# Keys for the row maxima summed from key differences in an eight-core attention kernel, with row sums, projections and the reciprocal moved to other periods

**Profiler page.** One profiled execution on the slowest core, in us unless ns is written; L12 is line 12 of the kernel. 1 busy time (PEld: TensorE's weight loads), 2 busy tenths in 40 slices (PEclk: granted clock), 3 DMA queues, 4 the chain that ended last, 5 costly groups with the idle time before them and its releaser, 6 DMA issues.

```text
span 483.8 us, 7719 instructions; the slowest of 8 cores (480.7 to 483.8 us)
## 1 busy us (share of the span) xinstructions
PE 456.0 (94%) x2909; PEld 242.9 (50%) x2909; DVE 285.8 (59%) x545; ACT 255.2 (53%) x384; POOL 317.5 (66%) x187
## 2 busy tenths in 40 slices
PE   3989999999999999999999999999997999978995
PEld 2555454545445454545545445444553463534895
DVE  6775565656556565646566565665469445693433
ACT  4764556555565546555555655645444655422654
POOL 4448777896978699598969979897985936000000
PEclk9999999999999999999999999999999979999998
DMA  3200000201020200104110100100003900000000
GB/s 109 44 13 0 2 13 22 59 3 34 2 44 2 35 24 8 34 2 83 2 34 25 12 24 2 35 2 23 22 2 84 262 4 1 2 0 0 2 1 11
DMA packets 30936, 13.08 MB, mean 27 GB/s; under 512 B 17450, under 2 KB 27828, under 8 KB 30900
## 3 DMA queue, kind: packets, MB, share of 16 engines
q1 hardware_dynamic: 30900, 12.60, 11.6%
HBM read 12.34 MB, written 0.19 MB: 26 GB/s over the span
## 4 chain that ended last, share of the span: by engine, by line
PE 82%; DVE 11%; ACT 3%; issue 1%; DMA 1%; POOL 1%; SPq 0%; DVEq 0%; POOLq 0%
PE pv L410 25%; PE scores L389 15%; PE mx L343 9%; DVE maxima L791 4%; PE misc L321 3%; PE misc L447 3%; DVE stats_half L1041 2%; PE misc L420 2%; PE misc L323 2%; PE scores L395 2%; PE misc L322 2%; PE A_half L1597 2%; PE B_half L1597 1%; PE B_half L1469 1%; DVE y L836 1%
## 5 line engine op out<-in xcount | busy, mean ns | idle before, releaser
L1031 POOL TENSOR_TENSOR key_sum<-key_sum,probs 128x1024 f32<-128x1024 f32 (+1 forms) x96 | 223.0, 2323 | 20.9 <-ACT probs L642 10.3
L791 DVE TENSOR_REDUCE maxima<-mx 128x2 f32<-128x1024 f32 x120 | 146.8, 1223 | 97.1 <-PE mx L343 97.0
L642 ACT ACTIVATE probs<-scores 128x1024 f32<-128x1024 f32 x128 | 124.3, 1023 | 84.6 <-PE scores L389 72.2
L410 PE MATMUL pv<-probs,v 128*64 128x512 f32 x512 | 123.7, 605 | 0.0
L343 PE MATMUL mx<-ka,q_hi 64*128 64x512 f32 x248 | 63.5, 508 | 2.3 <-DVE maxima L791 0.9
L410 PEld LDWEIGHTS pv<-probs,v 128*64 128x64 f32 x512 | 31.1, 136 | 57.4 <-issue 46.1
L389 PE MATMUL scores<-q_hi,kd_hi 64*128 64x512 f32 x256 | 54.0, 417 | 0.0
L389 PE MATMUL scores<-q_lo,kd_hi 64*128 64x512 f32 x256 | 50.7, 390 | 0.0
L389 PE MATMUL scores<-q_hi,kd_lo 64*128 64x512 f32 x256 | 50.6, 389 | 0.0
L343 PEld LDWEIGHTS mx<-ka,q_hi 64*128 64x128 f32 x248 | 23.4, 185 | 43.3 <-DVE maxima L791 23.1
L1031 POOL TENSOR_TENSOR key_sum<-probs 128x1024 f32<-128x1024 f32 (+1 forms) x16 | 36.9, 2308 | 5.5 <-ACT probs L642 5.5
(11 more groups left out here) (341 smaller groups left out, 649.8 us busy)
## 6 DMA issues: line engine op xcount, KB each, us to landing
inv_sum<-inv_sums SPq DMA_DIRECT2D x28, 128.0 KB, 3.2
w_raw<-in_L_ffn_W_dram SPq DMA_DIRECT2D x8, 256.0 KB, 6.3
w<-in_L_ffn_W_dram SPq DMA_DIRECT2D x8, 256.0 KB, 7.0
w_raw<-in_L_attn_W_qkv_dram SPq DMA_DIRECT2D x8, 128.0 KB, 3.2
sum_cols<-row_sum SPq DMA_DIRECT2D x56, 1.0 KB, 1.7
x<-in_L_attn_data_dram SPq DMA_DIRECT2D x4, 128.0 KB, 3.0
probs<-in_L_attn_W_qkv_dram SPq DMA_DIRECT2D x2, 256.0 KB, 5.9
w_out<-in_L_attn_W_out_dram SPq DMA_DIRECT2D x1, 512.0 KB
```

Source lines behind the costliest of these rows:

```text
L410: last = nc.tensor.matmul(pv[HALF[h], :], v[:, kt, cols], probs[:, u % RING, h, :], start=kt == 0, stop=kt == KEY_TILES - 1)
L642: nc.scalar.activation(probs[:, u % RING, :, :], scores[u % 2][:, :, :], ACT.Exp, scale=HD ** -0.5).then_inc(s["exp_done"], 1)
L791: nc.vector.tensor_reduce(maxima[:, i // 2, :, i % 2], mx[:, :, :], X, ALU.max).then_inc(s["mx_free"], 1)
L1031: nc.gpsimd.tensor_tensor(key_sum[half % 2][:, heads, :], old, probs[:, u % RING, heads, :], ALU.add).then_inc(s["keys_added"], 1)
```

**Starting point.**

| | before |
|---|---|
| three runs, us | 483.71, 485.75, 486.02 |
| median, us | 485.75 |
| the profiled execution: its own time, us | 485.83 |
| its span on the slowest core, us | 483.8 |
| spans of the eight cores, us | 480.7 to 483.8 |
| granted TensorE clock, cores | 0.990 to 0.992 |
| TensorE matmuls busy | 456.0 us, 94% of the span |
| VectorE busy | 285.8 us, 59% |
| ScalarE busy | 255.2 us, 53% |
| GpSimd busy | 317.5 us, 66% |
| chain that ended last, by engine | PE 82%, DVE 11%, ACT 3%, POOL 1% |

**Reference program.**

```python
def _L0_attn_ref(data, W_qkv, b_qkv, W_out, b_out):
    qkv = data @ W_qkv + b_qkv                      # then split into q, k, v of 16 heads x 64
    scores = jnp.einsum('nqhd,nkhd->nhqk', q, k)
    attention = jax.nn.softmax(scores / jnp.sqrt(jnp.float32(HD)), axis=3)
    out = jnp.einsum('nhql,nlhd->nqhd', attention, v).reshape(n, l, DIM)
    return out @ W_out + b_out

x = x + _layernorm(_L0_attn_ref(_layernorm(x, axis=-1), ...), axis=-1)
x = x + _layernorm(_L0_ffn_ref(_layernorm(x, axis=-1), ...), axis=-1)     # layer 2: mixture of experts, untouched
x = x + _layernorm(_L1_attn_ref(_layernorm(x, axis=-1), ...), axis=-1)    # layer 3: linear attention, untouched
x = x + _layernorm(_L1_ffn_ref(_layernorm(x, axis=-1), ...), axis=-1)     # layer 4: mixture of experts, untouched
```

**Modification.** The projection `ka` is left out for stages 1 to 7 (14 matmuls and 14 copies of ScalarE); the maxima's keys are made by VectorE instead, which adds each block of `kd` in PSUM to the block before it in SBUF, three additions of 128x256 in each stage. The first block of `kd` is the first block of both, so leads and sums share one tensor `keys` of seven blocks. In `places`, the row sums go from late to early in periods 1 and 5, the first key projection goes from period 3 to period 0, the second from early in period 6 to late in period 1, the second query projection from early to late in period 5, and the values from period 4 to period 3. VectorE reads a late `kd` or `q` behind the first maximum of the next period, and takes the reciprocal of the row sums in the period's number 2 of each half, ahead of the second maximum, where it was number 3. GpSimd's part is the same work for stage 0 with one subtraction split in two.

```diff
+def lead_block(k):
+
+    return block((k - 1) % 4)
+
+
+def lead_tile(kt):
+
+    at = lead_block(kt // 2).start + kt % 2 * P
+    return slice(at, at + P)
+
+
+def sum_block(k):
+
+    return block(3 + k)
...
     if p == 0:
-        early = [("ka", st + 1, 0)] if nxt else []
+        early = [("kd", st + 1, 0)] if nxt else []
+        late = [] if st else [("bias_row", 0)]
     elif p == 1:
-        early = [("ka", st + 1, 1)] if nxt else []
-        late = [("sum", 2 * st - 1)] if st else []
+        early = [("sum", 2 * st - 1)] if st else []
+        late = [("kd", st + 1, 1)] if nxt else []
     elif p == 2:
         early = [("q", st + 1, 0)] if nxt else []
-        late = [("proj", 2 * st - 2)] if st else [("bias_row", 0)]
+        late = [("proj", 2 * st - 2)] if st else []
     elif p == 3:
-        early = [("kd", st + 1, 0)] if nxt else []
+        early = [("v", 2 * st)] if st < PAIRS // 2 else []
         late = [("row", 2 * st + 1)]
-    elif p == 4:
-        early = [("v", 2 * st)] if st < PAIRS // 2 else []
     elif p == 5:
-        early = [("q", st + 1, 1)] if nxt else []
-        late = [("sum", 2 * st)] if nxt else [("token_sum", 2 * st)]
+        early = [("sum", 2 * st)] if nxt else []
+        late = [("q", st + 1, 1)] if nxt else [("token_sum", 2 * st)]
     elif p == 6:
-        early = [("kd", st + 1, 1)] if nxt else []
         if not nxt:
             second = [("token_proj", 2 * st)]
         late = [("proj", 2 * st - 1)] if st else [("bias_wide", 0)]
...
+        q_hi, q_lo, kd_lo = ([sb(f"{name}{b}", [P, TOKENS], F32R) for b in range(2)]
+                             for name in ("q_hi", "q_lo", "kd_lo"))
+        keys = [sb(f"keys{b}", [P, KEY_BLOCKS * OWN], F32R) for b in range(2)]
+        first_keys = sb("first_keys", [P, TOKENS], F32R)
...
-                    last = nc.tensor.matmul(out[:, h, :], q_hi[st % 2][HALF[h], tok], ka[st % 2][HALF[h], C[kc]],
-                                            start=True, stop=True)
+                    of = (first_keys[HALF[h], C[kc]] if st == 0 else
+                          keys[st % 2][HALF[h], sum_block(2 * kc).start:sum_block(2 * kc + 1).stop])
+                    last = nc.tensor.matmul(out[:, h, :], q_hi[st % 2][HALF[h], tok], of, start=True, stop=True)
...
                 if i == 0 and half > 1:
                     taken(("q", st, c))
-                    taken(("ka", st, 1))
+                    pe.wait_ge(s["misc_free"], in_misc[("kd", st, 1)] + 1)
                 wait(pe, s["mx_free"], in_mx[name])
                 max_pair(mx, half, i // 2, i % 2).then_inc(s["mx_full"], 1)
...
-                elif what == "ka":
+                else:
                     pe.wait_ge(s["w_split"], name[1] + 1)
-                    project_hi(take(name), name[1], name[2]).then_inc(s["misc_full"], 1)
-                else:
                     project_qk(take(name), what, name[2]).then_inc(s["misc_full"], 1)
...
                 if c == 0:
-                    nc.scalar.activation(kd_hi[st % 2][:, 0:WIDE], ps[:, 0:WIDE], ACT.Identity, bias=b_qk[:, st, 1:2])
-                    last = nc.scalar.copy(kd_hi[st % 2][:, WIDE:BANK], ps[:, WIDE:BANK])
+                    nc.scalar.activation(keys[st % 2][:, lead_block(0)], ps[:, 0:WIDE], ACT.Identity,
+                                         bias=b_qk[:, st, 1:2])
+                    last = nc.scalar.copy(keys[st % 2][:, lead_block(1)], ps[:, WIDE:BANK])
                 else:
-                    last = nc.scalar.copy(kd_hi[st % 2][:, C[1]], ps[:, :])
+                    last = nc.scalar.copy(keys[st % 2][:, lead_block(2).start:lead_block(3).stop], ps[:, :])
                 last.then_inc(s["k_lead"], 1)
...
             def rest_k(name):
                 _, st, c = name
-                hi, lo = kd_hi[st % 2], kd_lo[st % 2]
+                of, lo = keys[st % 2], kd_lo[st % 2]
                 dve.wait_ge(s["k_lead"], 2 * st + c + 1)
                 if c == 0:
                     nc.vector.scalar_tensor_tensor(out=lo[:, 0:WIDE], in0=misc[:, 0:WIDE], scalar=b_qk[:, st, 1:2],
-                                                   in1=hi[:, 0:WIDE].bitcast(F32), op0=ALU.add, op1=ALU.subtract)
-                    last = nc.vector.tensor_tensor(lo[:, WIDE:BANK], misc[:, WIDE:BANK], hi[:, WIDE:BANK].bitcast(F32),
-                                                   ALU.subtract)
+                                                   in1=of[:, lead_block(0)].bitcast(F32), op0=ALU.add, op1=ALU.subtract)
+                    nc.vector.tensor_tensor(lo[:, WIDE:BANK], misc[:, WIDE:BANK], of[:, lead_block(1)].bitcast(F32),
+                                            ALU.subtract)
+                    last = add_key_block(st, 1)
                 else:
-                    last = nc.vector.tensor_tensor(lo[:, C[1]], misc[:, :], hi[:, C[1]].bitcast(F32), ALU.subtract)
+                    nc.vector.tensor_tensor(lo[:, C[1]], misc[:, :],
+                                            of[:, lead_block(2).start:lead_block(3).stop].bitcast(F32), ALU.subtract)
+                    add_key_block(st, 2).then_inc(s["key_block_added"], 1)
+                    dve.wait_ge(s["key_block_added"], st)
+                    last = add_key_block(st, 3)
                 last.then_inc(s["misc_free"], 1)
+
+            def add_key_block(st, k):
+
+                of = keys[st % 2]
+                return nc.vector.tensor_tensor(of[:, sum_block(k)], misc[:, (k % 2) * WIDE:(k % 2 + 1) * WIDE],
+                                               of[:, sum_block(k - 1)].bitcast(F32), ALU.add)
...
+            behind_first = []
             for n, (first, second, early, late) in enumerate(every):
-                for name in first:
+                for name in first + behind_first:
                     fetch(name)
-                if n % UNIT_PERIODS == 3 and 7 <= n < 7 + UNIT_PERIODS * NORMAL:
-                    invert((n - 7) // UNIT_PERIODS)
+                if n % UNIT_PERIODS == 2 and 6 <= n < 6 + UNIT_PERIODS * NORMAL:
+                    invert((n - 6) // UNIT_PERIODS)
                 for name in second:
                     fetch(name)
                 if n % PERIODS == 7 and n // PERIODS + 2 <= LAST:
                     split_weights(n // PERIODS + 2)
-                for name in early + late:
+                behind_first = [name for name in late if name[0] in ("kd", "q")]
+                for name in early + [name for name in late if name not in behind_first]:
                     fetch(name)
                 if n == PAIRS * PERIODS - 1:
                     first_stats()
@@ -988,11 +1024,24 @@
                 nc.gpsimd.tensor_tensor(wv_lo[:, C[c]], wv_raw[:, C[c]], wv_hi[:, C[c]].bitcast(F32), ALU.subtract
```

More of the change, by code:

```diff
@@ L55, with block @@
 HC = H1 // P
+KEY_BLOCKS = 7
+def block(n):
+    return slice(n * OWN, (n + 1) * OWN)
+def lead_block(k):
[5 more added lines that the diff above has]
+    return block(3 + k)
 class Buffers:
@@ L171, in attention @@
         xT_hi, xT_lo = sb("xT_hi", [P, CHAIN_FROM + TOKENS], F32R), sb("xT_lo", [P, CHAIN_FROM + TOKENS], F32R)
-        q_hi, q_lo, kd_hi, kd_lo, ka = ([sb(f"{name}{b}", [P, TOKENS], F32R) for b in range(2)]
-                                        for name in ("q_hi", "q_lo", "kd_hi", "kd_lo", "ka"))
+        q_hi, q_lo, kd_lo = ([sb(f"{name}{b}", [P, TOKENS], F32R) for b in range(2)]
+                             for name in ("q_hi", "q_lo", "kd_lo"))
+        keys = [sb(f"keys{b}", [P, KEY_BLOCKS * OWN], F32R) for b in range(2)]
+        first_keys = sb("first_keys", [P, TOKENS], F32R)
         v = sb("v", [P, KEY_TILES, HEADS * HD])
@@ L386, in score @@
                 restart = kt < 2
-                for part, (keys, queries) in enumerate(((kd_hi, q_hi), (kd_hi, q_lo), (kd_lo, q_hi))):
+                lead, rest = keys[b][:, lead_tile(kt)], kd_lo[b][:, tok]
+                for part, (k_part, queries) in enumerate(((lead, q_hi), (lead, q_lo), (rest, q_hi))):
                     for h in range(2):
-                        last = nc.tensor.matmul(out[:, h, :], keys[b][HALF[h], tok], queries[b][HALF[h], C[c]],
+                        last = nc.tensor.matmul(out[:, h, :], k_part[HALF[h], :], queries[b][HALF[h], C[c]],
                                                 start=restart and part == 0, stop=not restart and part == 2,
@@ L597, in keys_for_maxima @@
             def keys_for_maxima(ps, st, kc):
-                return nc.scalar.activation(ka[st % 2][:, C[kc]], ps[:, :], ACT.Identity, bias=b_qk[:, st, 1:2])
+                return nc.scalar.activation(first_keys[:, C[kc]], ps[:, :], ACT.Identity, bias=b_qk[:, st, 1:2])
             def lead_q(name):
@@ L656, in fetch @@
                     lead_k(name)
-                elif what == "ka":
-                    keys_for_maxima(got(name), name[1], name[2]).then_inc(s["misc_free"], 1)
                 elif what == "v":
@@ L989, in rest_v_weights, with rest_q, rest_k @@
                                         ).then_inc(s["wv_split"], 1)
```

(27 more changed lines are left out.)

**Effect.** Run time stayed within half a per cent, up by 0.37%.

| | before | after |
|---|---|---|
| median of 9 runs each, us | 485.75 | 487.45 |
| lowest to highest, us | 483.71 to 486.15 | 485.98 to 487.74 |
| ratio after / before | | 1.0037, 95% interval 1.0024 to 1.0050 |
| the profiled execution: its own time, us | 485.83 | 487.45 |
| its span on the slowest core, us | 483.8 | 485.6 |

The kernel is 0.37% slower; the forecast was 488.0 us with a range of 483.5 to 490.5 us.

A forecast was written before the change was run, and what follows sets the result against it. TensorE was taken to set the attention's pace: 485.75 us, less 6.0 for 14 removed projections, plus 8.4 for seven standstills in period 2, gave 488.1 us; predicted 488.0 us, range 483.5 to 490.5 us.

The forecast's parts named there:

- The forecast's mechanism: Period 2: VectorE reads the second key projection behind the first maximum, freeing the misc bank too late for the query projection.
- TensorE sets the pace: Attention: TensorE matmuls busy 94% of the span, 82% of the chain of waits, so changes there reach the end almost whole.
- 14 projections of 0.43 us go, 6.0 us: TensorE: each removed projection held the engine 0.43 us, until the weighing behind it; 14 of them give 6.0 us.
- TensorE stands still 1.2 us in period 2, seven times, 8.4 us: Period 2: first query projection wants the misc bank at 214.29 us, free near 215.4 us; about 1.2 us, seven times.
- near 215.4: Period 2: time in us when the misc bank is free, after reduction, subtraction, two additions and a little wait between additions.
- the other items only change places and cost TensorE the same: TensorE's items other than the removed projections: they are only moved, with no change in their cost.
- the late query projection of period 5 does no harm: Period 5 into 6: no standstill of TensorE follows, as period 6 has no early item any more.
- the strongest way to a faster kernel: TensorE: additions overlap slack, or small waits vanish and the stall halves; about 482 us; faster by over 0.5% had chance 0.18.

The follow-up runs named there:

- both moves: Kernel after, with first query projection moved to period 3, values to period 4, bias row back to period 2: first to last scores 323.36 to 323.56 us; expected total not measured.

**Why the prediction was right, and where steps of it missed.**

The measured outcome is 0.37% slower, 487.45 us after 485.75. Its main cause is that TensorE stands still for VectorE in period 2 of seven of the eight stages, about 1.0 us each time (a stage is one pair of heads, in eight periods): the second key projection is now read behind the first maximum of the next period, with two more additions of VectorE on the same PSUM bank, and the query projection cannot start before that. This takes back all of the 5.5 us that the left-out projections give. With only the query projection moved from period 2 to period 3, and every addition still in place, that wait fell from 6.9 us to 0.0 and the kernel took 481.55 us. The forecast's mechanism was this one; that 488.0 us came so near to 487.45 us is in part luck, as two of its sizes were off and terms of stage 0 were missing.

- That TensorE sets the pace, so that its gains and losses reach the end almost whole: right inside the attention. With 0.33 us more of VectorE's work in front of the bank's release, each of the seven standstills grew by 0.31 to 0.35 us and no other period changed; the medians followed, 2.0 us for 2.3. That the period lengths on a core that kept its clock add up to +1.64 us and the medians differ by 1.7 is partly chance: between the slowest cores of the two profiled executions the attention grew by 3.1 us, and what lies behind it became 1.7 us shorter.
- That 14 projections of 0.43 us go, 6.0 us: the size of one was right, the count was one too high. In the kernel before, the projection in period 0 of stage 0 was followed by a wait of 0.90 us for VectorE's maximum and hid in it. With the projections alone left out of the kernel before, that period did not change, the other thirteen were 0.43 us shorter, 5.5 us in sum, and the kernel took 480.11 us, 0.9884 (0.9863 to 0.9905) of before.
- That TensorE stands still 1.2 us in period 2, seven times, 8.4 us: the mechanism was right, the size was too high. It was 1.0 us, 6.9 us in all. The excess is not in the durations that the forecast added up, but in its rounding. In the trace of the kernel before, the reduction ends at 213.80 us and the query projection starts at 214.29 us; 213.80 + 0.69 for the subtraction + 2 x 0.41 for the additions is 215.31 us, 1.02 us too late. The forecast wrote "near 215.4", which would be 1.1 us, and then 1.2. The plain sum came out right because two effects that it left out cancel. In the trace after the change an instruction of VectorE that nothing holds starts about 0.08 us before the one in front of it ends: the reduction from 217.03 us lasts 1.23 us, to 218.26, and the subtraction starts at 218.17. Against that, TensorE starts 0.15 us after the additions end (218.76 + 0.87 = 219.63, and 219.78 us). Where work is added, the distance of two starts counts: with one more addition of 0.41 us put in, each standstill grew by 0.33 us, and the kernel took 489.49 us. The Trainium skill, in "VectorE: DVE Perf Modes", section "The TRN2 errata — SBUF-src ops pay a fixed extra latency per instruction", gives an fp32 addition of two tensors (N + 151) / 0.96 ns, 691 ns for 512 elements and, worked out as an estimate, 424 ns for 256; the trace has 0.68 and 0.41 us, so it agrees for durations. The Trainium skill says in the section "The DRAIN you can't avoid" of the same page, "VectorE: DVE Perf Modes", that a next instruction which nothing holds starts earlier; the trace agrees, with 0.33 us from start to start.
- That the other items only change places and cost TensorE the same: this step failed, in stage 0. The output bias's row of 16 matmuls went from late in period 2 to late in period 0. There is no weighing of values in period 0 of stage 0 to cover the bank's release, so the row stands bare behind the key projection and waits 2.10 us. Putting the row back alone took 3.51 us from period 0, gave 1.84 to period 2 and 0.88 to period 1, where the key projection's reading on VectorE now delays a maximum: 0.74 us net, with 486.62 us measured. A small part went the other way: the first key projection costs 0.99 us in period 3 and 0.91 us in period 0, 0.08 us in each stage.
- On three of the eight cores the same row cost 1.5 us more. After the 2.10 us without a matmul they were granted 0.59 to 0.67 of the full clock over 4 us, the others 1.00, and the 16 matmuls took 3.38 to 3.53 us instead of 1.91. These three were the last to end, at 485.4 to 485.6 us. The forecast had no such term. It bears on the median, as the slowest core had a lower mean clock (0.986 to 0.989) in all nine executions; how much of the 1.7 us it makes was not measured by itself, since the time behind the last scores differs from core to core as well, 121.6 to 124.1 us before the change and 121.0 to 122.8 us after it.
- That the late query projection of period 5 does no harm: right. Period 5 changed by 0.03 us at most, and period 6 only lost the item that left it.
- That the earlier reciprocals and row sums might take small waits away from TensorE, the strongest way to a faster kernel: they took nothing from TensorE, whose periods 4 to 7 changed only by the items moved. GpSimd's wait of 32.3 us for the reciprocals went, and its idle time in front of its additions of the exponentials grew by as much, from 20.9 to 53.6 us.

For a core that keeps its clock the sum is -5.5 for the projections, +6.9 for the seven standstills, +0.8 for the bias row and -0.6 for the cheaper place of the key projection, +1.6 us, where the forecast had -6.0 + 8.4 = +2.4. With both standstills taken away, from the first scores to the last the attention took 323.4 us instead of 329.6 before: the whole gain is there once no item waits for the bank.

**What to carry to other kernels.**

Work moved from the busiest engine to one with slack is free only if nothing of the busiest engine waits behind it: find the buffer that the moved work holds (here one PSUM bank for all side items), and compare the time of its release with the time at which the next item wants it. If the release comes later, move that item by one slot before giving up the change. Look by itself at the first round of a pipeline, where the work that hides waits in all other rounds is missing. For what one more short instruction in a chain costs take the distance of two starts (0.33 us here), not its duration (0.41); for the moment of a release add the time until the waiting engine starts (0.15 us here). When two medians of slowest cores agree with a sum from one core, compare the slowest cores part by part before calling it closed.

**What the runs showed of the hardware that was not expected.**

- A standstill of TensorE of 2.10 us, the same on all eight cores, went with a lower granted clock on three of them and not on the other five (0.59 to 0.67 against 1.00 over the 4 us that hold it and most of the row). In the kernel with the extra addition, which keeps the row in period 0, three cores were slower in stage 0 again (45.31 to 45.42 us against 43.76 to 43.81). In the traced execution with the query projection moved and the row left in period 0 none was. In the four traced kernels without this standstill (the kernel before, the row put back, the projections alone left out, both moves) no core's clock fell in stage 0. So in these traces the fall comes only with the standstill, and not each time. The standstills of 1.0 to 1.3 us in period 2 were never followed by one: stages 1 to 6 took the same on all eight cores within 0.1 us.
- The total times point the same way, without traces to show where the clock fell. With the extra addition, the one execution in which all eight cores had a mean clock of 0.992 took 487.15 us, and the other four, with the slowest core at 0.983 to 0.988, took 488.45 to 490.32 us. With the row put back, the slowest core had 0.991 or 0.992 in eight of ten executions.
- The group of 16 bias matmuls ran at 1.91 us at the full clock and at 3.47 us on a core where the granted clock was 0.50, the lower level of 1.2 GHz, a factor of 1.8. The Trainium skill, in "TensorE: Matmul & The Clock Gate", section "Part 1: The HAM clock gate (the "warmup" mystery)", gives this gate two levels, 1.2 and 2.4 GHz; the 0.50 and 1.00 of these stretches agree with that.
- Two instructions of VectorE on the same bank, with no wait between them, overlap by 0.08 us (an addition of 0.41 us, the next one 0.33 us behind it).
